# Expert weights split into high and low parts per tile in the expert stage, instead of once in the attention stage

### What is the reference?

```python
def reference(x, ctx, ...):
    x = x + xattn(layernorm(x), ctx, ctx, Wq, bq, Wk, bk, Wv, bv, Wo, bo)   # softmax attention
    h = layernorm(x)
    probs = softmax(h @ gate_weight.T)             # 8 experts
    top_p, sel = top_k(probs, 2); top_p /= sum(top_p) + 1e-8
    out = swiglu(h, shared_gate_up, shared_down)
    for e in range(8):                             # cw: weight of expert e for each token, 0 if not picked
        out = out + cw[..., e:e+1] * swiglu(h, experts_gate_up[e], experts_down[e])
    return x + out
    # swiglu(h, gate_up, down): g, u = split(h @ gate_up.T); (silu(g) * u) @ down.T
```

### What was edited?

The first stage no longer splits weights, and `split_weights` is gone. The second stage loads a tile's raw weights in two halves into one of two new buffers `raw_tile`, two tiles ahead. While a tile is computed, ScalarE copies each unit of the next tile's weights to the high part, right after the silu of the same unit, and VectorE subtracts right after that unit's product. TensorE waits for the subtraction in place of the load. Tiles 0 and 1 are loaded after turn 6 of the first stage, and tile 0 is split in its last turns. Turns 27 to 31, which were unrolled, are now in the loop.

```diff
-            def load_units(tile, n, units, first=False):
-                expert = sp.value_load(expert_i[0:1, bass.ds(tile, 1)], min_val=0, max_val=EXPERTS)
-                for u in units:
-                    if not first:
-                        sp.wait_ge(s["unit_done"], UNITS * (tile - 2) + (u + 1))
-                    sp.dma_start(
-                        w_tile[n][:, UNIT_AT[u]:UNIT_AT[u] + UNIT_BLOCKS[u], :, :].rearrange("p b s c -> p (b s c)").bitcast(F32),
-                        split_weights[:, bass.ds(expert * (BLOCKS * BLOCK) + UNIT_AT[u] * BLOCK, UNIT_BLOCKS[u] * BLOCK)])\
-                      .then_inc(s[f"unit_loaded{n}_{u}"], 16)
+            def load_raw(tile, n, first=False):
+                expert = sp.value_load(expert_i[0:1, bass.ds(tile, 1)], min_val=0, max_val=EXPERTS)
+                for half in range(2):
+                    at, blocks = UNIT_AT[2 * half], UNIT_BLOCKS[2 * half] + UNIT_BLOCKS[2 * half + 1]
+                    if not first:
+                        sp.wait_ge(s["w_low_ready"], UNITS * (tile - 2) + 2 * half + 2)
+                    sp.dma_start(raw_tile[n][:, at:at + blocks, :].rearrange("p b c -> p (b c)"),
+                                 t["up_weights"][:, bass.ds(expert * (BLOCKS * P) + at * P, blocks * P)])\
+                      .then_inc(s[f"raw_loaded{n}_{half}"], 16)
...
             def tile_loads(k, j, units_left=True, rows_left=True):
                 tile = k * SLOTS + (j + AHEAD)
                 n = (j + AHEAD) % 2
                 if units_left:
-                    load_units(tile + 2, n, (0, 1))
+                    load_raw(tile + 2, n)
                 if rows_left:
                     load_rows(tile + 3, (j + 2 * AHEAD) % SLOTS, isinstance(tile, int) and tile == 0)
-                if units_left:
-                    load_units(tile + 2, n, (2, 3))
...
-            def split_low(n):
...
-                need(pool, "high_ready", n + 1)
-                pool.tensor_tensor(split_piece[:, :, 1, :], raw_piece[:].rearrange("p (b c) -> p b c", c=P), split_piece[:, :, 0, :],
-                                   ALU.subtract).then_inc(s["low_ready"], 1)
...
-            def split_high(n):
...
-                act.activation(split_piece[:, :, 0, :], raw_piece[:].rearrange("p (b c) -> p b c", c=P), ACT.Copy)\
-                   .then_inc(s["high_ready"], 1)
+            def unit_high(tile, n, u, loads):
+                act.wait_ge(s[f"raw_loaded{n}_{u // 2}"], 16 * loads)
+                if not (isinstance(tile, int) and tile < 2):
+                    act.wait_ge(s["unit_done"], UNITS * (tile - 2) + (u + 1))
+                blocks = slice(UNIT_AT[u], UNIT_AT[u] + UNIT_BLOCKS[u])
+                act.activation(w_tile[n][:, blocks, 0, :], raw_tile[n][:, blocks, :], ACT.Copy).then_inc(s["w_high_ready"], 1)
...
             def tile_steps(k, j, last=False):
                 tile, n = k * SLOTS + (j + AHEAD), (j + AHEAD) % 2
-                unit_silu(tile, 0)
-                unit_silu(tile, 1)
-                if not last:
-                    rowsT_high(tile + 1, 1 - n)
-                unit_silu(tile, 2)
-                unit_silu(tile, 3)
+                loads = 2 * k + ((j + AHEAD + 1) // 2 + 1)
+                for u in range(UNITS):
+                    unit_silu(tile, u)
+                    if not last:
+                        unit_high(tile + 1, 1 - n, u, loads)
+                        if u == 1:
+                            rowsT_high(tile + 1, 1 - n)
...
+            def unit_low(tile, n, u):
+                dve.wait_ge(s["w_high_ready"], UNITS * tile + (u + 1))
+                blocks = slice(UNIT_AT[u], UNIT_AT[u] + UNIT_BLOCKS[u])
+                dve.tensor_tensor(w_tile[n][:, blocks, 1, :], raw_tile[n][:, blocks, :], w_tile[n][:, blocks, 0, :], ALU.subtract)\
+                   .then_inc(s["w_low_ready"], 1)
...
-                unit_product(tile, n, 0)
-                unit_product(tile, n, 1)
-                if not (static and tile == 0):
-                    weighted_of(tile - 1, 1 - n, (j + AHEAD - 1) % SLOTS, static and tile <= 2)
-                if not last:
-                    rowsT_low(tile + 1, 1 - n)
-                unit_product(tile, n, 2)
-                unit_product(tile, n, 3)
+                for u in range(UNITS):
+                    unit_product(tile, n, u)
+                    if not last:
+                        unit_low(tile + 1, 1 - n, u)
+                    if u == 1:
+                        if not (static and tile == 0):
+                            weighted_of(tile - 1, 1 - n, (j + AHEAD - 1) % SLOTS, static and tile <= 2)
+                        if not last:
+                            rowsT_low(tile + 1, 1 - n)
...
-            def unit_of(tile, n, u, loads):
-                pe.wait_ge(s[f"unit_loaded{n}_{u}"], 16 * loads)
+            def unit_of(tile, n, u):
+                pe.wait_ge(s["w_low_ready"], UNITS * tile + (u + 1))
```

More of the change, by code:

```diff
@@ L41 @@
 BLOCKS = sum(UNIT_BLOCKS)
-PIECE_BLOCKS = 5
-PIECES = (EXPERTS + 1) * BLOCKS // PIECE_BLOCKS
-PIECE = PIECE_BLOCKS * P
 DOWN = 2 * UNITS * D
@@ L57 @@
 SLOTS = 4
+HIGHS_AT, LOWS_AT = PAIRS + 1, PAIRS + 4
 TURNS_B = (TILES_B - AHEAD) // SLOTS
@@ L101, in build @@
         routed = nc.dram_tensor("routed_rows", [SHARED_AT + TOKENS, ROW], F32, kind="Internal").ap()
-        split_weights = nc.dram_tensor("split_weights", [P, (EXPERTS + 1) * BLOCKS * BLOCK], F32, kind="Internal").ap()
         out = t["out"]
@@ L162, in build @@
         rows_f, rows_i = sb("rows_f", [P, 2 * TOP]), sb("rows_i", [P, 2 * TOP], I32)
-        raw_piece = sb("raw_piece", [P, PIECE])
-        split_piece = sb("split_piece", [P, PIECE_BLOCKS, 2, P], F32R)
         down_weights = sb("down_weights", [P, (EXPERTS + 1) * DOWN])
+        raw_tile = [sb(f"raw_tile{n}", [P, BLOCKS, P]) for n in range(2)]
         w_tile = [sb(f"w_tile{n}", [P, BLOCKS, 2, P], F32R) for n in range(2)]
@@ L200, in build @@
             "consts_loaded", "weights_loaded", "consts_ready", "bf16_ready", "const_step", "bias_ready", "padded",
-            "x_loaded", "ctx_loaded", "x_again_loaded", "raw_loaded",
+            "x_loaded", "ctx_loaded", "x_again_loaded",
             "stats1_done", "aggr1_done", "var1_done", "rstd1_done", "xn_done", "xT_done", "xT_ready",
@@ L210, in build @@
             "rank_done", "row_of_done", "next_row_done", "pick_rows_done", "rows_f_done", "rows_ready",
-            "rows_filled", "tokens_filled", "scattered", "high_ready", "low_ready", "split_stored",
+            "rows_filled", "tokens_filled", "scattered",
             "heads_ready", "tails_ready", "tails_stored", "zeros_stored", "tags_stored", "table_step", "tables_ready",
             *(f"rows_loaded{slot}" for slot in range(SLOTS)), "rowsT_done", "x_high_ready", "x_low_ready",
-            *(f"unit_loaded{n}_{u}" for n in range(2) for u in range(UNITS)), "unit_done", "unit_silu", "unit_product",
+            *(f"raw_loaded{n}_{half}" for n in range(2) for half in range(2)), "w_high_ready", "w_low_ready", "unit_done", "unit_silu", "unit_product",
             "y_tile_done", "y_tile_read", "added")}
@@ L257, in store_shared @@
                   .then_inc(s["shared_stored"], 16)
[L259 to L271, removed]
             def load_down(e):
@@ L284, in turn @@
                 store_shared(t_ - 6)
-                store_piece(t_ - 5)
-                load_piece(t_ - 4)
                 load_ctx(t_ - 1)
@@ L289, in turn, with load_rows, tile_loads @@
                 store_x1(t_ - 5)
+            def load_rows(tile, slot, first=False):
+                if not first:
+                    sp.wait_ge(s["added"], 32 * (tile - (SLOTS - 1)))
+                row = sp.value_load(row_i[0:1, bass.ds(tile, 1)], min_val=0, max_val=SHARED_AT + TOKENS - TILE)
+                sp.dma_start(rows_in[slot][:], routed[bass.ds(row, TILE), :].rearrange("(n p) r -> p n r", p=P))\
+                  .then_inc(s[f"rows_loaded{slot}"], 16)
+            def load_raw(tile, n, first=False):
+                expert = sp.value_load(expert_i[0:1, bass.ds(tile, 1)], min_val=0, max_val=EXPERTS)
+                for half in range(2):
+                    at, blocks = UNIT_AT[2 * half], UNIT_BLOCKS[2 * half] + UNIT_BLOCKS[2 * half + 1]
+                    if not first:
+                        sp.wait_ge(s["w_low_ready"], UNITS * (tile - 2) + 2 * half + 2)
+                    sp.dma_start(raw_tile[n][:, at:at + blocks, :].rearrange("p b c -> p (b c)"),
+                                 t["up_weights"][:, bass.ds(expert * (BLOCKS * P) + at * P, blocks * P)])\
+                      .then_inc(s[f"raw_loaded{n}_{half}"], 16)
+            def tile_loads(k, j, units_left=True, rows_left=True):
+                tile = k * SLOTS + (j + AHEAD)
+                n = (j + AHEAD) % 2
+                if units_left:
+                    load_raw(tile + 2, n)
+                if rows_left:
```

(69 more changed lines are left out.)

### What does the profiler show before the change?

One profiled execution on the slowest core, in us unless ns is written; L12 is line 12 of the kernel. 1 busy time (PEld: TensorE's weight loads), 2 busy tenths in 40 slices (PEclk: granted clock), 3 DMA queues, 4 the chain that ended last, 5 costly groups with the idle time before them and its releaser, 6 DMA issues.

```text
span 1500.0 us, 45683 instructions
## 1 busy us (share of the span) xinstructions
PE 1368.7 (91%) x14603; PEld 1279.0 (85%) x14604; DVE 789.6 (53%) x2225; ACT 625.7 (42%) x1387; POOL 607.8 (41%) x592
## 2 busy tenths in 40 slices
PE   5889857988988398999999999999999999999996
PEld 4767646766766388999999999999999999999996
DVE  4688957888886433444444444444443444444442
ACT  3776655767665222333333333333333333333331
POOL 0266645666664522333333333333333333333333
PEclk9999988999999689999999999999999999999998
DMA  1345564444445157777888788777777777777784
GB/s 50 101 150 178 161 114 135 129 143 132 130 129 175 53 154 223 227 238 235 249 249 249 234 244 254 246 240 238 238 233 243 240 241 246 245 240 251 233 258 105
DMA packets 189971, 293.69 MB, mean 196 GB/s; under 512 B 25823, under 2 KB 127962, under 8 KB 189914
## 3 DMA queue, kind: packets, MB, share of 16 engines
q1 hardware_dynamic: 156154, 270.91, 54.3%
q0 software_dynamic: 33760, 22.04, 9.8%
HBM read 242.65 MB, written 50.30 MB: 195 GB/s over the span
## 4 chain that ended last, share of the span: by engine, by line
PE 59%; DMA 3%; issue 2%; POOL 1%; SPq 1%; DVE 1%; POOLq 0%; ACT 0%; ACTq 0%; DVEq 0%
PE bank L1020 58%; DMA out_rows<-weighted,rows_in 2%; PE bank L1334 1%; DMA w_tile<-split_weights 1%; POOL routed_rows L434 1%; DMA routed_rows<-rows,rows_i 0%; SPq L358 0%; SPq L359 0%; POOLq L78 0%; POOL out_rows L480 0%; POOL xn L415 0%; POOL rstd L406 0%; SPq L320 0%; SPq L324 0%; DVE weighted L988 0%
## 5 line engine op out<-in xcount | busy, mean ns | idle before, releaser
L1020 PE MATMUL bank<-x_high,w_tile 128*128 128x256 f32 x3090 | 572.0, 287 | 14.4 <-DMA w_tile<-split_weights 7.9
L480 POOL DMA_INDIRECT out_rows<-weighted,rows_in x206 | 320.7, 1557 | 645.2 <-DVE weighted L988 341.3
L1020 PEld LDWEIGHTS bank<-x_high,w_tile 128*128 128x128 f32 x3090 | 482.5, 193 | 15.9 <-issue 15.0
L1020 PE MATMUL bank<-x_low,w_tile 128*128 128x256 f32 x1545 | 438.2, 284 | 0.0
L1020 PE MATMUL bank<-down_weights,hidden_unit 128*128 x3296 | 384.9, 275 | 1.7 <-DVE hidden_unit L976 1.7
L1020 PEld LDWEIGHTS bank<-down_weights,hidden_unit 128*128 128x128 f32 x3296 | 377.2, 192 | 1.9 <-issue 1.9
L973 DVE TENSOR_TENSOR hidden_unit<-bank,silu_unit 128x512 f32<-128x512 f32 x309 | 213.8, 692 | 271.1 <-ACT silu_unit L637 271.1
L637 ACT ACTIVATE silu_unit<-bank 128x512 f32<-128x512 f32 x309 | 184.5, 597 | 284.4 <-PE bank L1020 284.4
L1020 PEld LDWEIGHTS bank<-x_low,w_tile 128*128 128x128 f32 x1545 | 297.0, 192 | 0.0
L988 DVE TENSOR_SCALAR weighted<-bank,rows_in 128x128 f32<-128x128 f32 x206 | 62.8, 347 | 243.3 <-PE bank L1020 130.5
L645 ACT ACTIVATE x_high<-bank 128x256 fp32r<-128x256 f32 x103 | 39.6, 385 | 322.6 <-PE bank L1334 322.6
(11 more groups left out here) (111 smaller groups left out, 1292.7 us busy)
## 6 DMA issues: line engine op xcount, KB each, us to landing
w_tile<-split_weights SPq DMA_DIRECT2D x309, 512.0 KB, 5.0
w_tile<-split_weights SPq DMA_DIRECT2D x103, 384.0 KB, 4.3
split_weights<-split_piece SPq DMA_DIRECT2D x27, 640.0 KB, 3.2
rows_in<-routed_rows SPq DMA_DIRECT2D x103, 130.0 KB, 2.3
raw_piece<-in_up_pieces SPq DMA_DIRECT2D x27, 320.0 KB, 3.7
x_in<-in_x SPq DMA_DIRECT2D x32, 128.0 KB
x_again<-in_x SPq DMA_DIRECT2D x32, 128.0 KB
out_rows<-x SPq DMA_DIRECT2D x32, 128.0 KB
```

The source lines that it names most:

```text
L480: pool.indirect_dma_start(out[:, :], bass.IndirectOffsetOnAxis(rows_in[slot][:, half, AT_TOKEN:].bitcast(I32), 0), weighted[n][half][:], N ...
L1020: return pe.matmul(o_, l_, r_, start=start, stop=stop)
```

### What were the times without the change?

| | |
|---|---|
| median of 3 runs | 1498.38 us (1497.53 to 1500.36) |
| profiled execution: its time, its span | 1501.84 us, 1500.0 us |
| busy over the span: TensorE, VectorE, ScalarE, GpSimd | 91%, 53%, 42%, 41% |
| bytes moved, mean rate | 293.69 MB, 196 GB/s |
| load of a unit's split weights, issue to landing (median) | 5.0 us for 512 KB, 4.3 us for 384 KB |
| TensorE's wait for `w_tile` loads, 0 to 600 us | 6.8 us, once |
| the same, 700 to 1400 us | 1.1 us in 3 waits |

### Faster or slower?

Faster: a run takes 2.7% less time than it did.

The kernel after takes 1459.21 us (median of 4 runs, 1458.77 to 1459.86) beside 1499.37 us for the kernel before on the same chip: a ratio of 0.9731, 95% interval 0.9714 to 0.9748, or about 40 us less. The profiled span went from 1500.0 to 1457.0 us.

What follows compares the result with a forecast made beforehand. The prediction took the second stage to be bound by TensorE and put nothing on it. It credited 4 us in the first stage and 6 us between the stages, 10 us less in sum: 1488 us, range 1472 to 1510.

Steps and rivals of the forecast that it cites:

- The second stage gains and loses nothing: Second stage: TensorE-bound, with room on ScalarE (5.3 of 9.25 us a tile) and VectorE (6.4), so nothing was credited.
- the spare time for the second unit's product: Second stage: product ends at 1009.34 us, TensorE's down products at 1011.22, 1.9 us spare; after the change still 0.7 us early.
- The danger, a late raw tile ahead of ScalarE's silu: Second stage: raw loads landing after about 1009.3 us delay the second silu, some 0.35 us a tile, 103 times: 1525 us.
- The change acts in the first stage through ScalarE's copies, hidden by the fullness of TensorE and VectorE: 4 us: First stage: 27 copies (20 us of ScalarE) go; a fifth of that is credited, 4 us.
- TensorE and VectorE, 89% and 88% busy, hide most of what goes away: First stage, 100 to 200 us: these busy shares hide most of the removed 20 us of ScalarE and 42 us of GpSimd.
- TensorE's wait of 6.8 us for the first weight loads, between the stages, goes: 6 us: Between the stages: the wait should go because raw tiles are loaded from early on; 6 us credited.
- The chances: Whole kernel: faster 0.64, same 0.12, slower 0.24.
- the lower end of the range: Whole kernel: the fastest time in the forecast range, 1472 us.

### Why was the prediction wrong about the size?

The main cause: in the first stage GpSimd's subtraction of 1.56 us held up VectorE's small comparison `picks` in 23 of its 32 turns, 2.26 us in most of them in place of 0.19. VectorE's residual came that much later, TensorE waited some 1.45 us a turn for it, and a turn took 14.09 us. Without the subtraction it takes 12.76. With nothing but that subtraction put back into the new kernel, it took 1498.8 us on a chip where the old kernel took 1503.0: 0.9969 of the old kernel in place of 0.9731, some 36 us.

- *The second stage gains and loses nothing.* The outcome is right. TensorE is busy all the time there in both kernels, and from the last scatter to the end it takes 970.5 us beside 972.8. The sizes held: the copy took 0.62 us (0.6 forecast), the subtraction 0.68 (below 0.69), the raw load landed after 3.6 us (3.7 forecast). The timing built on them did not. The forecast took the end of the old kernel's down products from a row with 29 of the 32, so the spare time for the second unit's product was 2.2 us and not 1.9. It had the raw load land 0.7 us behind the start of the down products and push that product to 0.7 us ahead of need; the load landed about 2.2 us before they began, and the product kept its 2.2 us. The danger, a late raw tile ahead of ScalarE's silu, cost ScalarE one wait of 0.5 us from 700 to 1400 us.
- *The change acts in the first stage through ScalarE's copies, hidden by the fullness of TensorE and VectorE: 4 us.* This is the step that failed. The direction was right, the term was mis-sized: the first stage ended 40.7 us earlier, not 4. The copies are in fact hidden whole: put back alone they left the turn at 12.76 us and the time at 0.9733 of the old kernel, beside 0.9731 without them. The term that mattered was GpSimd's subtraction, listed as 42 us of work and credited with nothing. Its own time is indeed free: moved to a place in the turn where VectorE reduces out of PSUM, it left the time at 0.9738. What it stopped was not free.
- *TensorE and VectorE, 89% and 88% busy, hide most of what goes away.* Here the busy share misled. About 2.1 us of VectorE's 14.09 us a turn were a wait inside one instruction, and the profile counted it as busy. The old kernel's trace had the sign of it: 2.27 us for the 128x32 elements of `picks`, and 0.23 us for `pick_rows` with as many.
- *TensorE's wait of 6.8 us for the first weight loads, between the stages, goes: 6 us.* This step failed too; only 2.3 us came of everything behind the last scatter. The wait was not for the first loads: it ended at 580.62 us, 53 us behind the last scatter's start, and its load was issued behind SyncE's eight stores of zero rows. In the new kernel the same stores stand ahead of a raw load, ScalarE waits 8.3 us for that tile, and TensorE 5.8 us for the product behind it. Before, then after:

```profile
565.89 9.32 SPq L359 DMA_DIRECT2D routed_rows<-shape_consts  x8
576.25 0.99 SPq L324 DMA_DIRECT2D w_tile<-split_weights  x2
...
580.62 0.79 PE L1020 MATMUL bank<-x_high,w_tile 128*128 128x256 f32 x2 [6.78 <-DMA w_tile<-split_weights]
```
```profile
520.16 8.97 SPq L335 DMA_DIRECT2D routed_rows<-shape_consts  x8
530.16 0.99 SPq L285 DMA_DIRECT2D raw_tile<-in_up_weights  x2
...
533.84 0.63 ACT L558 ACTIVATE w_tile<-raw_tile 128x512 fp32r<-128x512 f32 x1 [8.29 <-DMA raw_tile<-in_up_weights]
...
535.94 0.77 PE L1002 MATMUL bank<-x_high,w_tile 128*128 128x256 f32 x2 [5.80 <-DVE hidden_unit L954]
```

- *The chances.* Faster was the likeliest outcome and came, though not by the terms that it was forecast from; the lower end of the range, 1472 us, was 13 us too high, since no case in it had an engine off the path holding up one that is on it.

Not settled: some 6 us of the 40 that the old kernel does not win back when only its subtraction is shrunk to two columns. They lie in turns 27 to 32, where the trace points to the old kernel's first weight loads ahead of the residual's reload and to the turns that it had unrolled; the intervals of the two times still overlap.

The Trainium skill, page "SBUF — State Buffer", section "Who interferes with whom", says that VectorE and GpSimd share a pair of SBUF ports under an exclusive lock, and that whoever issues first has it for the whole instruction while the other blocks fully. The trace agrees that one of the two waits to the other's end: `picks` ended 0.05 to 0.07 us behind the subtraction in each of the 23 turns. It does not show which was issued first; by the recorded starts it was `picks`, and it waited all the same. The same section has `cast` and `tensor_scalar`, in two-port modes, take the pair as well as `tensor_tensor` with two inputs in SBUF, and `tensor_reduce` never on this chip; here a `tensor_scalar` waited 2.25 us and a cast 2.19, which agrees if they ran in such a mode, and no run shows their mode. The reductions beside the subtraction did not wait, but they read PSUM. That this lock is the mechanism is inferred from the pattern; no run shows the lock itself.

### What carries over to other kernels?

Compare a small VectorE instruction's time with another of the same size: if it is many times longer and ends together with a GpSimd instruction, its busy time may be a wait, and the wait can be on the path although GpSimd is not. Moving the GpSimd instruction away shows whether it is. Here both cures worked: moving it to where VectorE reduces out of PSUM, and taking it off GpSimd. Splitting the VectorE instruction into four smaller ones did not dodge it: that took the time from 0.9969 to 1.0082 of the old kernel, some 17 us more.

### What was not expected of the hardware?

- The wait begins ahead of GpSimd's recorded start: `picks` started at 313.26 us, the subtraction, by the profile, at 313.91. What it strikes is what VectorE has at that point out of SBUF, as far as these runs go: the comparison of two tensors, the `tensor_scalar` put in its place, and, in two of the old kernel's unrolled turns, a cast of 128x4 elements, 0.20 us otherwise, behind which `picks` took its 0.19:

```profile
397.60 2.19 DVE L783 CAST top_index_f<-top_index 128x4 f32<-128x4 uint32 x1
...
399.93 0.19 DVE L791 TENSOR_TENSOR picks<-shape_consts,top_index_f 128x32 f32<-128x32 f32 x1
```

- Not every GpSimd instruction on SBUF does it. With the subtraction moved, GpSimd's normalisation (two `tensor_scalar` instructions of 128x128) ran from 313.61 to 315.21 us and `pick_rows`, two tensors in SBUF, took its 0.19 us at 314.23. In the kernel before and the kernel after it never took more than 0.24 us. By the same section of the Trainium skill, "Who interferes with whom" on the page "SBUF — State Buffer", a VectorE instruction with two inputs in SBUF contends with a GpSimd instruction that reads SBUF; the measurement decides, and here they did not.
- Taking the traffic from 293.69 to 165.66 MB did nothing for TensorE in the second stage, which was full with either.
